# The first convolution of a scan stage made at the end of the stage before it

**Trace summary.** One profiled execution on the slowest core, in us unless ns is written; L12 is line 12 of the kernel. 1 busy time (PEld: TensorE's weight loads), 2 busy tenths in 40 slices (PEclk: granted clock), 3 DMA queues, 4 the chain that ended last, 5 costly groups with the idle time before them and its releaser, 6 DMA issues. The chain is left out here.

```text
span 2235.4 us, 42564 instructions
## 1 busy us (share of the span) xinstructions
PE 2071.2 (93%) x14462; PEld 1576.5 (71%) x14463; DVE 1499.4 (67%) x2769; ACT 1195.1 (53%) x2375; POOL 1445.1 (65%) x957
## 2 busy tenths in 40 slices
PE   6998999999999988999999888989789999999998
PEld 5776546999999635666666656666554479999994
DVE  6777583333333559999999999999976633333335
ACT  4665322222222249999899898988832222222222
POOL 7675003767767319999999999998940047676660
PEclk9999999999999989998889999999899999999999
DMA  7000100000000422322332222222233000000004
GB/s 293 1 0 2 38 1 10 26 25 25 25 23 25 110 67 92 99 95 88 97 100 92 95 96 96 96 93 90 86 143 129 3 17 25 23 26 24 24 24 117
DMA packets 72200, 141.93 MB, mean 63 GB/s; under 512 B 9964, under 2 KB 43758, under 8 KB 69783
## 3 DMA queue, kind: packets, MB, share of 16 engines
q1 hardware_dynamic: 62998, 121.87, 16.4%
q0 software_dynamic: 9088, 18.63, 3.0%
HBM read 123.82 MB, written 16.65 MB: 63 GB/s over the span
## 5 line engine op out<-in xcount | busy, mean ns | idle before, releaser
L2124 POOL TENSOR_TENSOR m_seen<-m_state,experts 128x1024 f32<-128x1024 f32 x256 | 599.5, 2362 | 64.3 <-DVE m_state L2178 59.9
L2178 DVE TENSOR_TENSOR_SCAN m_state<-experts,ps 128x512 f32<-128x512 f32 x448 | 541.1, 1236 | 5.4 <-PE ps L1682 4.5
L1699 PE MATMUL ps<-ident,m_seen 128*128 128x128 f32 x2048 | 302.1, 296 | 27.4 <-POOL m_seen L2124 27.4
L1699 PEld LDWEIGHTS ps<-ident,m_seen 128*128 128x128 f32 x2048 | 264.6, 154 | 72.5 <-POOL m_seen L2124 44.8
L1903 ACT ACTIVATE experts<-delta,experts 128x512 f32<-128x512 f32 x448 | 291.3, 713 | 1.0 <-DVE delta L2204 0.5
L1411 POOL COPY f_weights<-experts 128x1898 f32 x142 | 252.2, 1776 | 23.5 <-issue 23.0
L1386 POOL DMA_INDIRECT expert_out<-f_yout,f_back_to x142 | 140.3, 988 | 181.6 <-issue 156.2
L1276 PE MATMUL ps<-zu,f_weights 128*128 128x128 f32 x1988 | 244.3, 277 | 5.3 <-issue 3.7
L1276 PE MATMUL first_up_ps<-f_xT,f_weights 128*128 128x128 f32 x1988 | 244.4, 277 | 5.0 <-issue 3.5
L1276 PEld LDWEIGHTS ps<-zu,f_weights 128*128 128x128 f32 x1988 | 234.7, 193 | 8.4 <-issue 8.3
L1276 PEld LDWEIGHTS first_up_ps<-f_xT,f_weights 128*128 128x128 f32 x1988 | 234.8, 193 | 8.2 <-issue 8.1
(11 more groups left out here) (393 smaller groups left out, 3937.9 us busy)
## 6 DMA issues: line engine op xcount, KB each, us to landing
experts<-m_rows SPq DMA_DIRECT2D x144, 512.0 KB, 3.7
experts<-in_experts SPq DMA_DIRECT2D x17, 1461.0 KB, 19.3
tokens<-f_rows SPq DMA_DIRECT2D x8, 512.0 KB, 5.1
f_rows<-expert_out SPq DMA_DIRECT2D x8, 512.0 KB, 7.1
f_cols<-expert_out SPq DMA_DIRECT2D x8, 512.0 KB, 7.3
expert_out<-f_yout,f_back_to POOLq DMA_INDIRECT x142, 2.3
out<-X SPq DMA_DIRECT2D x4, 512.0 KB, 3.2
X<-in_x SPq DMA_DIRECT2D x4, 448.0 KB, 6.3
```

Source lines behind the costliest of these rows:

```text
L1699: mm = pe.matmul(Y[:, i // 2, at:at + P], seen[:, n % SEEN, h, i * P:(i + 1) * P], ident[:], is_transpose=True, start=(n == 0 and at == 0) ...
L2124: pool.tensor_tensor(seen[:, n % SEEN], state[:, n % RING], c_rep[:, Q % C_RING, n % C_GROUP, :].unsqueeze(1).to_broadcast([P, HALF, SEG]) ...
L2178: dve.tensor_tensor_scan(state[:, n % RING, h, :], decay_, drive_, before_, ALU.mult, ALU.add).then_inc(s_state, 1)
```

**Old kernel.**

- time, median of 3 runs: 2241.92 us (2238.49 to 2246.43)
- the profiled execution's own time, its span: 2237.22 us, 2235.4 us
- mean granted TensorE clock: 0.957
- busy: TensorE, its weight loads: 93%, 71%
- busy: VectorE, GpSimd, ScalarE: 67%, 65%, 53%
- six combining steps of VectorE (line 1104) from 763.66 us: 1.66 us
- end of the last `down` but one (line 1251): 799.74 us
- start of the scan block: 804.97 us of the span
- TensorE clock, 762 to 773, 798 to 805, 805 to 817, 817 to 827.2 us: 0.95, 0.82, 0.82, 0.63
- memory traffic in those four stretches: 291, 0, 87, 166 GB/s

**Task.**

```python
def block(x, attn, mamba, moe):                 # x: (4, 1024, 128) f32
    x = x + attention(layernorm(x), attn)       # 16 heads of 8, window of 32
    x = x + mixture(layernorm(x), moe)          # 8 experts of 938, top 2, and one shared expert
    x = x + scan(layernorm(x), mamba)           # 2 layers, 256 channels, 16 states, 4 taps
    return x + mixture(layernorm(x), moe)

def mamba_layer(x, W_in, conv_w, conv_b, W_x, W_dt, b_dt, A_log, Dvec, W_out):
    u, z = split(x @ W_in.T)
    u = silu(causal_conv1d(u, conv_w) + conv_b)
    dt, Bm, Cm = split(u @ W_x.T, [8, 24])
    dt = softplus(dt @ W_dt.T + b_dt)
    y = selective_scan(u, dt, -exp(A_log), Bm, Cm, Dvec)
    return (y * silu(z)) @ W_out.T
```

**Change tried.** Unit 0's convolution and SiLU are made in the mixture block (n = 0): the four taps of the first half ahead of the last `down`, two taps of the second half ahead of `turn_out` and two after it, in the PSUM banks `tb_ps` and `xt_ps`; ScalarE makes the two SiLUs into `turned`, which unit 0 now uses as `u`. The taps are loaded by layer: layer 0's ahead of the expert rows, layer 1's after all of them. `x_w`, `dt_w` and `minus` are loaded there too. GpSimd multiplies layer 0's taps in the mixture, and layer 1's in the scan block. In the scan block `turn(1)` and the wait for the weights come after the first unit's `subtract`. Some small tiles of the second mixture (`first`, `yout`) move to other memory.

```diff
@@ -145,7 +145,13 @@
         xn = lodge(SEG)
         dA = lodge(DECAYS * HALF * SEG).rearrange("p (r h t) -> p r h t", r=DECAYS, h=HALF)
         in_wT = dA[:, 0].rearrange("p h t -> p (h t)")[:, 0:NL * DI]
-        first_weights = [(in_wT, "m_inT"), (conv_b, "m_conv_b"), (skip, "m_skip"), (decay, "m_A_log")]
+        turned = lodge(HALF * SEG)
+        first_u = turned.rearrange("p (h t) -> p h t", h=HALF)
+        x_w = sb("x_w", [P, NL * HALF, XR])
+        dt_w = sb("dt_w", [2 * NS + RANK + 1, NL * DI])
+        minus = sb("minus", [3 * 32, 32], BF16)
+        first_weights = [(in_wT, "m_inT"), (conv_b, "m_conv_b"), (skip, "m_skip"), (decay, "m_A_log"), (x_w[:].rearrange("p a r -> p (a r)"), "m_xT"),
+                         (dt_w[2 * NS:2 * NS + RANK + 1, :], "m_dtT"), (minus[:], "m_minus")]
         row_summed = sem("row_summed")
         s_out = sem("s_out")
         summed = [0]
...
@@ -881,7 +887,8 @@
                     if n == 0:
                         s_pre, s_pads, s_first_stats, s_first_var, s_first_std, s_first_rstd, s_first_ln, s_first_turn = (
                             ts(x) for x in ("pre", "pads", "first_stats", "first_var", "first_std", "first_rstd", "first_ln", "first_turn"))
-                        s_first_cols = ts("first_cols")
+                        s_first_cols, s_taps, s_first_conv = ts("first_cols"), ts("taps"), ts("first_conv")
+                        FIRST_WEIGHTS = 16 * (1 + len(first_weights))
 
                     EARLY_GROUPS, LATE_GROUPS = range(GROUPS - LATE), range(GROUPS - LATE, GROUPS)
 
@@ -1116,7 +1123,7 @@
                                     variances(dve, s_first_stats, s_first_var, FIRST_TILES, 1, summed[0] + GROUP)
                                 if n == 0 and k == 3:
                                     inverses(dve, s_first_std, s_first_rstd, 1, FIRST_TILES)
-                                    dve.wait_ge(s_pre, 16 * (1 + len(first_weights)))
+                                    dve.wait_ge(s_pre, FIRST_WEIGHTS)
                                     for t in range(GROUP):
                                         ins = layernorm(dve, xn[:, t * P:(t + 1) * P], t)
                                     ins.then_inc(s_first_ln, 1)
@@ -1183,7 +1190,21 @@
                                 if n == 0 and (g, c) == (LATE_GROUPS[1], 3):
                                     act.wait_ge(s_first_turn, 1)
                                     act.activation(scan_xT[:, 0, PAD:PAD + SEG], tb_ps[:], ACT.Copy).then_inc(s_first_cols, 1)
-                            shared(chunk, copy_out, LATE_GROUPS, beside_late)
+                            def first_silu(h):
+
+                                act.wait_ge(s_first_conv, h + 1)
+                                act.activation(first_u[:, h, :], (tb_ps, xt_ps)[h][:], ACT.Silu, bias=conv_b[:, h:h + 1])
+
+                            def end_late(g):
+
+                                if n == 0:
+                                    act.wait_ge(s_pre, FIRST_WEIGHTS)
+                                    first_silu(0)
+                                copy_out(g)
+                                if n == 0:
+                                    first_silu(1)
+
+                            shared(chunk, end_late, LATE_GROUPS, beside_late)
 
                         @block.tensor
                         def _(pe):
@@ -1333,7 +1354,28 @@
                                     for t in range(GROUP):
                                         mm = pe.transpose(tb_ps[:, t * P:(t + 1) * P], xn[:, t * P:(t + 1) * P], ident[:])
                                     mm.then_inc(s_first_turn, 1)
-                            shared(chunk, end, LATE_GROUPS, beside_late)
+                            def convolve_first(h, taps):
+
+                                for k in taps:
+                                    at = PAD - TAPS + 1 + k
+                                    mm = pe.matmul((tb_ps, xt_ps)[h][:], conv_w[:, 0, k, h * P:(h + 1) * P], scan_xT[:, 0, at:at + SEG], start=(k == 0), stop=(k == TAPS - 1))
+                                if taps[-1] == TAPS - 1:
+                                    mm.then_inc(s_first_conv, 1)
+
+                            def end_late(g):
+
+                                if n == 0:
+                                    pe.wait_ge(s_pads, 2)
+                                    pe.wait_ge(s_first_cols, 1)
+                                    convolve_first(0, range(TAPS))
+                                down(g, NC - 1)
+                                if n == 0:
+                                    convolve_first(1, range(TAPS // 2))
+                                turn_out(g)
+                                if n == 0:
+                                    convolve_first(1, range(TAPS // 2, TAPS))
+
+                            shared(chunk, end_late, LATE_GROUPS, beside_late)
 
                         @block.sync
                         def _(sp):
@@ -1350,15 +1392,21 @@
                                 sp.dma_start(tokens_out[n].rearrange("(t p) d -> p t d", p=P)[:, j, :], rows[:, j, :]).then_inc(s_written, 16)
                             for q in range(2):
                                 sp.wait_ge(s_home[q], (SLOTS + 1 - q) // 2 * 16)
+                            def load_taps(l, done):
+
+                                sp.dma_start(conv_w[:, l].rearrange("p k d -> p (k d)"), a["m_taps"][:, l * TAPS * DI:(l + 1) * TAPS * DI].to_broadcast([P, TAPS * DI])).then_inc(done, 16)
+
+                            if n == 0:
+                                load_taps(0, s_pre)
+                                for dst, name in first_weights:
+                                    sp.dma_start(dst, a[name]).then_inc(s_pre, 16)
                             for c in range(QUARTERS):
                                 for q, g in enumerate((G0, G1)):
                                     j = slice(c * NT // QUARTERS, (c + 1) * NT // QUARTERS)
                                     sp.dma_start(g[:, j, :],
                                                  expert_out[n][q * B * T:(q + 1) * B * T, :].rearrange("(t p) d -> p t d", p=P)[:, j, :]).then_inc(s_g[c], 16)
-                                if n == 0 and c == 0:
-                                    sp.dma_start(conv_w.rearrange("p l k d -> p (l k d)"), a["m_taps"].to_broadcast([P, NL * TAPS * DI])).then_inc(s_pre, 16)
-                                    for dst, name in first_weights:
-                                        sp.dma_start(dst, a[name]).then_inc(s_pre, 16)
+                            if n == 0:
+                                load_taps(1, s_taps)
                             if n == 1:
 
                                 for c in range(QUARTERS):
@@ -1427,10 +1475,10 @@
                             for t in range(SLOTS - 2, SLOTS):
                                 home(t, t % 2)
                             if n == 0:
-                                pool.wait_ge(s_pre, 16 * (1 + len(first_weights)))
-                                for l in range(NL):
-                                    pool.tensor_tensor(conv_w[:, l], conv_w[:, l], in_wT[:, l * DI:(l + 1) * DI].unsqueeze(1).to_broadcast([P, TAPS, DI]), ALU.mult)
+                                pool.wait_ge(s_pre, FIRST_WEIGHTS)
+                                pool.tensor_tensor(conv_w[:, 0], conv_w[:, 0], in_wT[:, 0:DI].unsqueeze(1).to_broadcast([P, TAPS, DI]), ALU.mult).then_inc(s_pads, 1)
                                 pool.memset(scan_xT[:, :, 0:PAD], 0.0).then_inc(s_pads, 1)
+                                pool.wait_ge(s_taps, 16)
 
 
         def mamba():
@@ -1457,11 +1505,8 @@
                 GROUPS = NS // C_GROUP
 
                 gateT_w = tb("gateT_w", [P, NL * DI])
-                x_w = tb("x_w", [P, NL * HALF, XR])
-                dt_w = tb("dt_w", [2 * NS + DT_ROWS, NL * DI])
                 out_w = tb("out_w", [P, NL * HALF, D])
                 spread = tb("spread", [3 * 32, NS * P], BF16)
-                minus = tb("minus", [3 * 32, 32], BF16)
 
                 parts = tb("parts", [3 * 32, 2, SEG], BF16)
                 delta_u = tb("delta_u", [P, 2, HALF, SEG])
@@ -1474,7 +1519,6 @@
                 b_rep = lodge(len(AWAY) * SEG).rearrange("p (n t) -> p n t", n=len(AWAY))
                 shift = lodge(NT)
                 bc = lodge(SEG, 2 * NS + DT_ROWS)
-                turned = lodge(HALF * SEG)
                 last = lodge(NL * STREAMS * HALF * NS).rearrange("p (l s h n) -> p l s h n", l=NL, s=STREAMS, h=HALF)
                 across = lodge(TILES * DI).rearrange("p (i d) -> p i d", d=DI)
                 b_across = lodge(TILES * NS)
@@ -1482,8 +1526,8 @@
                 rows_out = [nc.dram_tensor(f"m_rows_{k}", (2 * NS, SEG), F32, kind="Internal").ap() for k in range(2)]
 
                 z = lambda U: zu[:, 1 - U % 2, 0:HALF, :]
-                u = lambda U: zu[:, U % 2, HALF:2 * HALF, :]
-                y = turned.rearrange("p (h t) -> p h t", h=HALF)
```

(37 more changed lines are left out.)

**Predicted.** The change was taken to act where VectorE's combining and TensorE's chunks alternate late in the mixture, and on the scan head's serial chain. Terms -2 + 4.4 - 8.1 + 0.7 = -5.0 us gave 2237 us, range 2231 to 2243.

**After the run.** The kernel needs nearly the same time, 0.28% less.

The changed kernel takes 2234.85 us (median of 22 runs, 2231.38 to 2243.22), the kernel before 2241.47 us (median of 22, 2237.85 to 2249.59). The ratio is 0.9972, with a 95% interval of 0.9964 to 0.998: 6.3 us less, with 4.5 to 8.1 us as bounds.

What follows compares the result with a forecast made beforehand.

Steps and rivals of the forecast that it cites:

- The head: Scan stage's head: sixteen passes (9.27 us) and their activations leave; rounding copy starts at about 4.1 us, not 12.15: 8.1 gained.
- ScalarE's own start: Scan head: the second table load ends 3.8 us after the boundary, a short exponential follows; rounding copy at about 4.1 us.
- The end of the mixture block: Mixture stage's end: convolution halves ahead of the last down product and around the turn put the end 4.4 us later.
- The case in which these passes run at half clock: Mixture's end: granted clock falls, sixteen passes take twice as long (+7 us), late expert rows cost 2 more; about 2246 us.
- GpSimd against VectorE: Last two token groups of the mixture: one shorter, likely earlier tap product holds VectorE up less; 2 us gained.
- The price that was foreseen: Late mixture: first quarter of expert rows, asked for some 4 us later, may hold VectorE for about a microsecond.
- From the rounding copy to the first scan: Scan head: 10.1 us of ScalarE, TensorE and VectorE by turns stay; 0.7 us added for slower passes, TensorE being idler.

**Why the prediction was right, and which terms were off.**

The forecast was 5.0 us less, 2237 us in a range of 2231 to 2243; measured were 2234.85 us, 6.3 us less by the ratio (4.5 to 8.1). It was the sum of four terms, each of which can be read from the traces as part of the interval from VectorE's last copy of routed experts' rows, just ahead of the part that the change touches, to the first scan: 76.6 us before, 70.2 after, a difference of 6.5 us.

The main cause is the shorter head of the scan block, 8.2 us, of which 4.3 us are given back at the end of the mixture block; the split of the tap loads and products adds 2.5 us. With the convolution back in the scan block and only the loads and products changed, the kernel took 2238.96 us against 2241.51 (ratio 0.9987, 0.9977 to 0.9997). With the convolution moved and both tap products left in the mixture, it took 2236.73 (0.9981, 0.997 to 0.9992); that kernel loses 1.1 us elsewhere, as three more small loads stand ahead of GpSimd's products. So neither half is the whole.

- **The head, forecast -8.1 us: measured -8.20.** The milestone here is the rounding copy, ScalarE's first copy of the projection out of PSUM. Before, it stood 12.15 us behind the block's start, at the end of sixteen passes, two SiLUs and the projection. The forecast said that ScalarE's own start (norm, table load, exponential) would be next in line, at about 4.1 us. It is: 3.95 us in both profiled executions, while TensorE's projection was ready 2 us earlier. This is why taking off 9.27 us of passes and the SiLUs brings 8.2 and no more. The forecast took this start over from the profile as one piece; 0.96 us of it is ScalarE waiting for VectorE's variances, and one VectorE instruction in that chain takes 1.29 us beside GpSimd's addition of 1.33 us (810.62 and 810.50), where the same instruction took 0.21 us at 225.60 us with no such neighbour. By these numbers about 0.9 us more could be had by starting GpSimd's addition later; no run tried it.
- **The end of the mixture block, forecast +4.4 us: measured +4.31** (6.35 to 10.66, from the start of the last down product but one to the scan block). Half a convolution ahead of the last down product costs 3.60 us, of which 0.65 us was waiting before; the other half stands around the turn, the transposition of the last group's result. The passes ran at full clock, the level of 2.4 GHz: the granted clock was 1.00 from 798 to 810.4 us. Before, it was 1.00 from 800 to 802.2 us and 0.56 from there to 805, where TensorE had 0.85 us of work. The sixteen passes took 7.46 us here and 9.27 in the head, where they began at a clock of 0.50. The case in which these passes run at half clock, which would have made the kernel slower (about 2246 us), did not come about.
- **GpSimd against VectorE, forecast -2 us: measured -2.55** (48.04 to 45.49, from the last copy of routed rows to the last down product but one; -2.35 in another pair of executions). The reading of the profile held: two combining steps, VectorE's additions of routed rows, took 3.75 us because GpSimd's tap products ran beside them. The size was off because the forecast left open whether the one product that stays would still collide. It did not: it began 9.8 us after the last copy in place of 14.6 and was over before the first step. The price that was foreseen, about a microsecond of waiting for the late expert rows, was 0.85 us (1.25 in the second execution). Asking for the rows ahead of the taps took that wait away and lost more: the product then fell on the steps, six of which took 3.75 us in place of 1.66.
- **From the rounding copy to the first scan, forecast 10.1 us and 0.7 for slower passes: measured 10.06.** This term was off the most in the profiled execution. The forecast charged it because TensorE would be idler ahead of the four passes of the step-size product. TensorE was: it idled 2.65 us ahead of them in place of 0.74. But the passes took 1.98 us (2.00 before) at a granted clock of 0.98, and only behind them it fell to 0.50, the level of 1.2 GHz, as it had behind the same passes before. Other executions with the same 2.65 us of idling show that the cost is real and varies: the passes took 2.19 us in the second execution of the changed kernel (granted clock 0.88, interval 10.27 us), 2.06 with the convolution moved alone (0.95, 10.14) and 2.65 with the rows asked for ahead of the taps (0.73, 10.72), against 1.98 to 2.00 in three executions of the kernel before (10.01 to 10.09). So slower passes came in three of four executions, 0.7 us is about the most that they cost, and it was chance that the first one paid nothing. What sets the moment at which the clock falls stays open.

The four misses, 0.1, 0.1, 0.55 and 0.7 us, all lie on the same side and make up the 1.5 us by which the sum of -5.0 fell short of -6.5.

The two profiled executions show 3.2 us between their spans and not 6.6, as the execution of the kernel before that was profiled reached the late part of the mixture 3.7 us earlier. In a third execution of that kernel, on another chip than its second, it came there at 754.29 us, just where the changed kernel did, and took 2241.19 us. What stays open is why executions differ so much ahead of the change (1.8 us of it by about 170 us of the span, 3.4 by about 220) and, by up to 3 us, in the scan stage; the changed kernel had scan stages of 817.2 and 820.1 us, the three kernels with part of the change or with the rows asked for first 816.4 to 820.9, the kernel before 817.8 to 817.9 in three executions, which is too few to tell whether the change has a part in it.

**What to carry to other kernels.**

When the head of a stage is one chain, take the work off it and then look for the next engine that is late: here ScalarE's start, two table loads with VectorE's variances between them, set the limit at 3.95 us, and the projection, ready 2 us earlier, gained nothing more. Work moved across a boundary is not free in the place where it lands: count what now waits behind it, pass by pass. And place GpSimd's elementwise work with two SBUF inputs where VectorE does not combine two SBUF tensors. Here halving its length brought 1.4 us (with the product still beside the combining steps, the interval was 46.65 us in place of 48.04), and moving it out of their way another 0.7 to 1.2.

**What the runs showed of the hardware.**

VectorE's combining step, with both tensors in SBUF, does not run beside GpSimd's product: in five executions such steps ended 0.14 to 0.16 us after it (770.04 and 769.90, 769.99 and 769.85, 773.99 and 773.83, 774.96 and 774.81, 771.77 and 771.63 us). VectorE's gate product, with one input in PSUM, ran beside it at its usual 0.69 us (at 764.20 in the changed kernel, while GpSimd was busy from 764.05 to 766.41). The Trainium skill's page "SBUF — State Buffer", section "Who interferes with whom", says that a VectorE instruction with two SBUF inputs contends with a GpSimd instruction that reads SBUF, and calls the port pair that the two engines share an exclusive lock; the trace agrees, as such a step ended only once GpSimd's product was over.

ScalarE's change from the square root's table to the exponential's took 1.31 us from the end of one activation (812.92) to the start of the next (814.23), 1.28 of it the load. The Trainium skill's page "ScalarE: Activation LUTs", section "What ACT_TABLE_LOAD costs", has about 1.28 us for the load, which the trace shows too, and adds 1.38 us of draining; here no such time appears between the two activations, and the measurement decides.
